# Wide attention: two PSUM banks for scores and P, two for V, and ScalarE copies of Q and K, in another order

## The diff under test

Q and K each get an SBUF buffer (`raw`), filled by a new ScalarE copy; VectorE reads it instead of PSUM, and TensorE waits for the copy instead of for VectorE. Scores and P get two banks of their own, V another two. All four compute engines get another order, and some pieces another distance: on TensorE scores go from 3 to 2 behind and V from 2 to 3, on VectorE the row sum goes from 3 to 4.

```diff
--- before.py
+++ after.py
@@ -1356,6 +1356,7 @@
         rot = [sb(f"rot{n}", [P, 2, 2, QUADS, P]) for n in range(2)]
         cross = [sb(f"cross{n}", [P, 2, QUADS, P]) for n in range(2)]
         whole = [sb(f"whole{n}", [P, 2, 2, QUADS, P]) for n in range(2)]
+        raw = [sb(f"raw{n}", [P, 2, QUADS, P]) for n in range(2)]
         later_keys = sb("later_keys", [P, QUADS, SEQ])
         v_sb = sb("v", [P, 2, 2, PAIRS, D1])
         sd = sb("sd", [P, 2, H1, SEQ])
@@ -1370,11 +1371,12 @@
         rest_st = sb("rest_st", [P, 2, GROUP, 6])
 
         ps_qk = ps("ps_qk", [P, 2, 512])
-        ps_svt = ps("ps_svt", [P, 4, 512])
+        ps_sp = ps("ps_sp", [P, 2, 512])
+        ps_v = ps("ps_v", [P, 2, 512])
         ps_o = ps("ps_o", [P, 2, GROUP, P])
-        scores_ps = ps_svt[:, :, 0:QUADS * SEQ]
-        v_ps = ps_svt[:, 0:2].rearrange("p b (n d) -> p b n d", d=D1)
-        pt_ps = ps_svt[:, 2:4].rearrange("p b (n t) -> p (b n) t", t=P)
+        scores_ps = ps_sp[:].rearrange("p a (b c) -> p b a c", b=2)
+        v_ps = ps_v[:].rearrange("p b (n d) -> p b n d", d=D1)
+        pt_ps = ps_sp[:].rearrange("p b (n t) -> p (b n) t", t=P)
 
         newton, from_halves = sem("newton"), sem("from_halves")
         near_sems, mid_sems, far_sems, last_sems = ([sem(f"{part}_{n}") for n in ("sums", "ready", "newton")]
@@ -1382,6 +1384,7 @@
         weighed, paired, combined = sem("weighed"), sem("paired"), sem("combined")
         xn_ready, xt_made, xt_ready = sem("xn_ready"), sem("xt_made"), sem("xt_ready")
         qk_made = [sem("q_made"), sem("k_made")]
+        raw_kept = [sem("q_kept"), sem("k_kept")]
         crossed = [sem("q_crossed"), sem("k_crossed")]
         rotated = [sem("q_rotated"), sem("k_rotated")]
         moved = [[sem(f"{m}_moved{n}") for n in range(2)] for m in "qk"]
@@ -1481,9 +1484,9 @@
                 pool.tensor_tensor(chosen[:, 0], chosen[:, 0], chosen[:, 1], ALU.add).then_inc(paired, 1)
 
             def step(i, u):
-                for stage, behind in ((rotate(1), 2), (divide, 4), (add_bias, 5), (rotate(0), 1), (subtract_max, 3),
+                for stage, behind in ((rotate(1), 2), (subtract_max, 3), (divide, 4), (add_bias, 5), (rotate(0), 1),
                                       (own_product, 6)):
-                    if stage is subtract_max and isinstance(i, int):
+                    if stage is own_product and isinstance(i, int):
                         for g in weighed_in(i):
                             pair_up(g)
                     if has(i - behind, NT):
@@ -1509,9 +1512,9 @@
                     if n == 0:
                         pe.wait_ge(xt_ready, t + 1)
                         if late(t, 1):
-                            pe.wait_ge(crossed[1], t)
+                            pe.wait_ge(raw_kept[1], t)
                     else:
-                        pe.wait_ge(crossed[0], t + 1)
+                        pe.wait_ge(raw_kept[0], t + 1)
                     weight = (k.l1_wq, k.l1_wk)[n]
                     for half in range(2):
                         for j in range(QUADS):
@@ -1522,16 +1525,17 @@
 
             def project_v(i, t, v):
                 if late(t, 1):
-                    pe.wait_ge(s_taken, t)
+                    pe.wait_ge(v_ready, t)
                 for b in range(2):
                     for half in range(2):
-                        mm = pe.matmul(ps_svt[half * SEQ:(half + 1) * SEQ, b], xt[:, v, b * SEQ:(b + 1) * SEQ],
+                        mm = pe.matmul(ps_v[half * SEQ:(half + 1) * SEQ, b], xt[:, v, b * SEQ:(b + 1) * SEQ],
                                        k.l1_wv[:, half], start=True, stop=True)
                 mm.then_inc(v_made, 1)
 
             def scores(i, t, v):
                 pe.wait_ge(moved[0][v % 2], 16 * PIECES + 8 * PIECES * (t - v % 2))
-                pe.wait_ge(v_ready, t + 1)
+                if late(t, 1):
+                    pe.wait_ge(s_taken, t)
                 if late(t, 2):
                     pe.wait_ge(pt_ready, t - 1)
                 pe.wait_ge(moved[1][v % 2], 16 * PIECES + 8 * PIECES * (t - v % 2))
@@ -1541,7 +1545,7 @@
                         of = slice(h % 2 * D1, (h % 2 + 1) * D1)
                         for b in range(2):
                             rows = slice(b * SEQ, (b + 1) * SEQ)
-                            mm = pe.matmul(scores_ps[rows, h, j * SEQ:(j + 1) * SEQ], whole[0][of, v % 2, h // 2, j, rows],
+                            mm = pe.matmul(scores_ps[rows, h // 2, h % 2, j * SEQ:(j + 1) * SEQ], whole[0][of, v % 2, h // 2, j, rows],
                                            whole[1][of, v % 2, h // 2, j, rows], start=True, stop=True)
                 mm.then_inc(s_made, 1)
 
@@ -1556,6 +1560,7 @@
 
             def values(i, t, v):
                 pe.wait_ge(pt_ready, t + 1)
+                pe.wait_ge(v_ready, t + 1)
                 if late(t, 1):
                     pe.wait_ge(x_added, t)
                 if has(i, NT):
@@ -1579,8 +1584,8 @@
                 mm.then_inc(y_made, 1)
 
             def step(i, u):
-                for stage, behind in ((project(0), 1), (out_project, 5), (x_transpose, 0), (scores, 3), (project(1), 1),
-                                      (p_transpose, 4), (project_v, 2), (values, 4)):
+                for stage, behind in ((project(0), 1), (out_project, 5), (project(1), 1), (x_transpose, 0), (p_transpose, 4),
+                                      (project_v, 3), (scores, 2), (values, 4)):
                     if has(i - behind, NT):
                         stage(i, i - behind, (u - behind) % 4)
 
@@ -1593,6 +1598,14 @@
                     act.wait_ge(xt_made, t - 1)
                 act.activation(xn[:, v % 2], k.x_res[:, t], ACT.Identity, scale=k.ln_scale[:, bass.ds(t, 1)],
                                bias=k.ln_shift[:, bass.ds(t, 1)]).then_inc(xn_ready, 1)
+
+            def keep_raw(n):
+                def stage(t, v):
+                    act.wait_ge(qk_made[n], t + 1)
+                    if late(t, 1):
+                        act.wait_ge(crossed[n], t)
+                    act.copy(raw[n][:].rearrange("p f j t -> p f (j t)"), ps_qk[:]).then_inc(raw_kept[n], 1)
+                return stage
 
             def x_copy(t, v):
                 act.wait_ge(xt_made, t + 1)
@@ -1641,11 +1654,12 @@
                     act.wait_ge(far_sems[2], SCALED)
                 if isinstance(i, int) and i == GROUP * BOUNDS[3] - 1:
                     act.wait_ge(last_sems[2], SCALED)
-                for stage, behind in ((o_copy, 5), (v_copy, 3), (normalise, 0), (x_copy, 0), (p_copy, 4), (exponential, 3)):
-                    if stage is p_copy and isinstance(i, int):
+                for stage, behind in ((o_copy, 5), (keep_raw(0), 1), (normalise, 0), (exponential, 3), (keep_raw(1), 1),
+                                      (x_copy, 0), (p_copy, 4), (v_copy, 3)):
+                    if stage is exponential and isinstance(i, int):
                         for g in weighed_in(i):
                             weigh(g)
-                    if stage is exponential and isinstance(i, int):
+                    if stage is v_copy and isinstance(i, int):
                         for g in loaded_in(i):
                             act.wait_ge(combined, g - k.choice_bufs)
                             load_choices(act, k, g)
@@ -1658,14 +1672,14 @@
         def _(dve):
             def rotate(n):
                 def stage(t, v):
-                    dve.wait_ge(qk_made[n], t + 1)
+                    dve.wait_ge(raw_kept[n], t + 1)
                     if late(t, 1):
                         dve.wait_ge(rotated[n], t)
                     if late(t, 2):
                         dve.wait_ge(moved[n][v % 2], 8 * PIECES * (t - v % 2))
-                    src = ps_qk[:].rearrange("p f (j t) -> p f j t", t=P)
+                    src = raw[n]
                     dve.tensor_tensor(rot[n][:, v % 2].rearrange("p f j t -> p (f j) t"),
-                                      src.rearrange("p f j t -> p (f j) t"), bc(k.cos[:], 1, 2 * QUADS), ALU.mult)
+                                      src[:].rearrange("p f j t -> p (f j) t"), bc(k.cos[:], 1, 2 * QUADS), ALU.mult)
                     dve.tensor_tensor(cross[n][:, 0], src[:, 1], bc(k.neg_sin[:], 1, QUADS), ALU.mult)
                     dve.tensor_tensor(cross[n][:, 1], src[:, 0], bc(k.sin[:], 1, QUADS), ALU.mult)\
                         .then_inc(crossed[n], 1)
@@ -1675,8 +1689,9 @@
                 dve.wait_ge(s_made, t + 1)
                 if late(t, 2):
                     dve.wait_ge(pt_made, t - 1)
-                dve.tensor_tensor(sd[:, v].rearrange("p (h j) s -> p h (j s)", h=4), scores_ps,
-                                  bc(later_keys[:].rearrange("p j s -> p (j s)"), 1, 4), ALU.add).then_inc(s_taken, 1)
+                dve.tensor_tensor(sd[:, v].rearrange("p (b a j) s -> p b a (j s)", b=2, a=2), scores_ps,
```

(8 more changed lines are left out.)

## What the kernel has to compute

```python
q, k, v = split_heads(x @ Wq), split_heads(x @ Wk), split_heads(x @ Wv)
q, k = apply_rope(q), apply_rope(k)          # pairs: x1*cos - x2*sin, x1*sin + x2*cos
sim = jnp.einsum('bid,bjd->bij', q, k) * scale
sim = jnp.where(causal[None], sim, -jnp.inf)
attn = jax.nn.softmax(sim, axis=-1)
out = jnp.einsum('bij,bjd->bid', attn, v)
...
return out @ Wo + bo
```

## Baseline

| what | us |
|---|---|
| median of 3 runs (1818.46 to 1820.56) | 1819.02 |
| the profiled execution's own time | 1821.34 |
| its span | 1819.5 |
| PE busy | 1600.0 (88%) |
| DVE busy | 1429.1 (79%) |
| POOL busy | 1410.0 (77%) |
| ACT busy | 955.4 (53%) |
| 1300 to 1350 us, in the wide stage: PE, DVE, POOL, ACT busy of 50 | 49.83, 43.26, 42.42, 20.01 |

### One profiled run, no edit

How to read it: one execution, slowest core, us unless ns; L and a number is a source line. 1 busy time by engine, 2 the same in 40 slices (tenths; PEclk the granted TensorE clock), 3 DMA queues, 4 the chain that set the end, 5 groups by cost and what they waited for, 6 DMA issues and landing times. The chain is left out here.

```text
span 1819.5 us, 63420 instructions
## 1 busy us (share of the span) xinstructions
PE 1600.0 (88%) x24717; PEld 1344.4 (74%) x24719; DVE 1429.1 (79%) x3215; ACT 955.4 (53%) x2012; POOL 1410.0 (77%) x1270
## 2 busy tenths in 40 slices
PE   4999999999998455799999999999999679829886
PEld 2888888777777454688888788888888459728776
DVE  6988888888885852888998998888888475678775
ACT  3788888778773413255455444444444271036554
POOL 3887787988895544899899999888888437677776
PEclk9999999999998766899999999999999878959999
DMA  9000050000000312544544334343343137452222
GB/s 257 18 10 6 8 194 15 20 17 17 16 14 1 110 50 84 129 113 111 127 120 110 94 96 99 96 98 97 97 98 97 33 117 220 130 177 81 75 76 57
DMA packets 155077, 154.08 MB, mean 85 GB/s; under 512 B 37246, under 2 KB 106944, under 8 KB 154160
## 3 DMA queue, kind: packets, MB, share of 16 engines
q1 hardware_dynamic: 128912, 125.14, 25.5%
q0 software_dynamic: 6704, 15.61, 2.9%
q10 hardware_dynamic: 19312, 11.48, 2.4%
HBM read 58.77 MB, written 26.71 MB: 47 GB/s over the span
## 5 line engine op out<-in xcount | busy, mean ns | idle before, releaser
L1452 POOL TENSOR_TENSOR wa_rot<-wa_rot,wa_cross 128x1024 f32<-128x1024 f32 x128 | 306.9, 2397 | 43.9 <-DVE wa_cross L1670 42.9
L417 POOL TENSOR_TENSOR choice<-choice,sa_mx 128x1024 f32<-128x1024 f32 x128 | 245.4, 1917 | 77.1 <-DVE sa_mx L665 76.2
L1518 PE MATMUL wa_ps_qk<-wa_xt,l_w 128*128 128x128 f32 x2048 | 269.0, 286 | 16.6 <-DVE wa_cross L1670 13.8
L1518 PEld LDWEIGHTS wa_ps_qk<-wa_xt,l_w 128*128 128x128 f32 x2048 | 244.5, 196 | 29.5 <-DVE wa_cross L1670 12.3
L1667 DVE TENSOR_TENSOR wa_rot<-wa_ps_qk,cos 128x1024 f32<-128x1024 f32 x128 | 155.6, 1216 | 36.7 <-PE wa_ps_qk L1518 36.6
L1617 ACT COPY wa_pt<-wa_ps_svt 128x1024 f32<-128x1024 f32 x64 | 64.9, 1015 | 219.4 <-PE wa_ps_svt L1554 219.4
L665 DVE TENSOR_REDUCE sa_mx<-choice 128x16 f32<-128x1024 f32 x128 | 154.7, 1209 | 0.0
L1458 POOL TENSOR_TENSOR wa_sd<-wa_sd,wa_mx 128x1024 f32<-128x1024 f32 x64 | 121.9, 1904 | 33.3 <-DVE wa_mx L1683 32.9
L545 PEld LDWEIGHTS sa_ps_o<-sa_vbd,sa_pt 128*64 128x64 f32 x4096 | 135.8, 138 | 11.5 <-issue 8.0
L545 PE MATMUL sa_ps_o<-sa_vbd,sa_pt 128*64 128x18 f32 x4096 | 140.0, 211 | 1.8 <-DVE sa_o L694 1.8
L534 PE MATMUL sa_ps_st<-ident,choice 128*128 128x128 f32 x1024 | 135.7, 275 | 4.4 <-ACT choice L606 1.5
(11 more groups left out here) (317 smaller groups left out, 4058.6 us busy)
## 6 DMA issues: line engine op xcount, KB each, us to landing
wa_whole<-wa_rot SPq DMA_DIRECT2D x1024, 64.0 KB, 2.0
choice_dram<-sa_zero_rows SPq DMA_DIRECT2D x32, 256.0 KB, 3.3
choice<-choice_dram ACTq DMA_DIRECT2D x22, 256.0 KB, 3.8
x_res<-in_x_dram SPq DMA_DIRECT2D x16, 256.0 KB, 6.5
sa_ctx_t<-in_ctx_t_dram SPq DMA_DIRECT2D x64, 64.0 KB, 1.8
c_index<-in_index_dram SPq DMA_DIRECT2D x2, 2048.0 KB, 7.7
xn_dram<-choice SPq DMA_DIRECT2D x16, 256.0 KB, 3.0
cs_ctx_t<-in_ctx_t_dram SPq DMA_DIRECT2D x16, 256.0 KB, 2.9
```

The source lines that it names most:

```text
L417: pool.tensor_tensor(sd[:, v % 4], sd[:, v % 4], mx[:, v % 4].unsqueeze(2).to_broadcast([P, H0, SEQ]), ALU.subtract).then_inc(sub_ready, 1)
L1452: pool.tensor_tensor(rot[n][:, v % 2], rot[n][:, v % 2], cross[n][:], ALU.add)\
L1518: mm = pe.matmul(ps_qk[:, half, j * P:(j + 1) * P], weight[:, half, j], xt[:, v], start=True, stop=True)
```

## Forecast, written ahead of the run

The prediction took TensorE as the limit of the wide attention stage, at 10.78 us a tile. Its terms summed as 1819 - 7 - 2 - 6 + 13 + 18 - 5 = 1830 us, range 1807 to 1849.

## Measured

The edit cost 13.9% of the run time.

| | before | after |
|---|---|---|
| median of 4 runs, us | 1819.79 (1818.46 to 1822.68) | 2073.6 (2071.88 to 2078.45) |
| span of the profiled execution, us | 1819.5 | 2071.5 |
| its granted TensorE clock | 0.944 | 0.911 |
| first to last group of scores, us | 745.0 to 1430.4: 685.4 | 748.1 to 1682.0: 933.9 |
| VectorE busy, us | 1429.1 | 1666.0 |

The ratio is 1.139 (95% interval 1.1362 to 1.1418): slower by 254 us. (Ratios leave out a run that is over 1.5% above the fastest of its kernel; that is one run in this document, one of 2068.25 us.) The stretch between the first and the last scores alone is 248.5 us longer, so nearly all of it lies in the middle of the wide stage, 14.8 us a tile where it was 10.9.

What follows compares the result with a forecast made beforehand.

Steps and rivals of the forecast that it cites:

- strongest other side: Buffers absorb group work and the queue's wait, TensorE stays gapless: 1819 - 15 = 1804 us; faster by over 0.2% got 0.27.
- TensorE is the limit: Wide attention stage: K projection returns after 10.78 us with hardly an idle moment; every matmul stays, so this floor stays.
- ScalarE has room for them on average: Two added ScalarE copies of 128x1024, about 1.0 us each, fit; only waits inside the tile and stage ends can change.
- 7 us less at the end, 2 at the start: Ends of the wide stage: scores one step earlier shorten the final serial chain by 7 us, the first tiles by 2.
- 13 us for scores that come too soon behind the moves: Mid-stage: K's last piece, moved by one queue, lands after TensorE wants it; about 0.2 us a tile, 13 us.
- 18 us less 5 for the group work between the tiles: Twelve groups: weighting delays P's copy 0.85 us, statistics and adding delay the mask 1.1; 18 us, 5 overlapping the queue's wait.

## Review

### Why the prediction was wrong

The forecast was 1830 us, within 1807 to 1849; 2073.6 us were measured. It gave "slower" a chance of 0.60, and that came, but for none of its reasons, which is luck. Its own strongest other side, 1804 us, lay outside its range.

The main cause of the 254 us is that VectorE now multiplies Q and K out of SBUF, by tables that are in SBUF too. A VectorE operation with two SBUF inputs and an operation of GpSimd take turns. With the input's place as the only difference (VectorE read the projections' weights, which lie in SBUF, instead of Q and K in PSUM; no copies, no other order), the kernel before took 2037.45 us instead of 1822.14: 215 of the 254 us. In its timeline a GpSimd subtraction of 1.90 us that began inside a VectorE product took 2.81 us, and the next VectorE product, of 0.68 us, took 2.39 us and ended 0.55 us after the subtraction. This agrees with the Trainium skill, page "SBUF — State Buffer", section "SBUF: two separate sides", which says that VectorE and GpSimd share a pair of ports under an exclusive lock, that a VectorE operation with two SBUF inputs takes it against a GpSimd operation that reads SBUF, and that "the other fully blocks".

The kernel before had already shown it. VectorE's adding of the expert layer's groups has two SBUF inputs; it runs 15 times in the stage, and each time an operation of GpSimd that began inside it was longer by 0.37 to 0.46 us than the median of its line (2.37 us for the rotation's sum, 0.46 us for the small product):

```profile
724.06 0.68 DVE L1712 TENSOR_TENSOR x_res<-x_res,choice 128x512 f32<-128x512 f32 x1
...
724.22 2.75 POOL L1452 TENSOR_TENSOR wa_rot<-wa_rot,wa_cross 128x1024 f32<-128x1024 f32 x1 [2.74 <-DVE wa_cross L1670]
...
1002.67 0.78 DVE L1712 TENSOR_TENSOR x_res<-x_res,choice 128x512 f32<-128x512 f32 x1
1002.86 0.90 POOL L1476 TENSOR_TENSOR wa_own_prod<-x_res,l_wc 128x128 f32<-128x128 f32 x1
```

Point by point:

- **TensorE is the limit, and as the change keeps every matmul its 10.78 us a tile stay the floor.** The floor was read rightly; that the kernel would stay on it was not. TensorE was busy 199.36 of 200 us between 1200 and 1400 us before, and 163.65 of 200 after.
- **"ScalarE has room for them on average. What can change is waits inside the tile, and the ends of the stage." This is the step that failed.** It took every operation's duration over from before. The copies did cost about 1.0 us each (1007 ns) and ScalarE had room. But the diff also moved an input of 384 VectorE operations from PSUM to SBUF, and the sum had no term for that. VectorE's busy time rose by 236.9 us and GpSimd's by 156.6 us, with no work added to either. With VectorE at 43.26 and GpSimd at 42.42 of 50 us before, neither had room for it. With the source alone moved, the stretch from the first to the last group of scores went from 685.4 to 897.1 us (753.3 to 1650.4); with ScalarE's copies in the old order it was 904.9. So beside the turns the copies and their handoff add next to nothing, 2041 us beside 2037. What they cost without the turns, in an order made for them, no run shows.
- **7 us less at the end, 2 at the start.** Neither came. From the last K projection's start to the end of the last output projection it was 38.4 us before (1410.78 to 1449.15) and 42.3 after (1660.08 to 1702.33). From the first transpose to the first scores it was 28.0 us and is 29.3.
- **13 us for scores that come too soon behind the moves.** After the change TensorE waited 9.8 us for the moves, 7 times. In a kernel with 14.8 us a tile the queue has far more room than the sum assumed, so this neither confirms nor refutes the term.
- **18 us less 5 for the group work between the tiles.** The wait named, transposes behind the division, is the largest of all, 134.6 us; but 47.8 us of it lie between 1200 and 1600 us, and the last group was added at 1223 us. What it waits for is the division, which takes 2713 ns in the mean instead of 1904. The term can't be read out of these runs.
- **The code of TensorE had no term.** The new order makes the stretch ahead of TensorE's loop 114 instructions longer (counted in the program; no trace shows it). By the blocks of 256 that the last section names, the loop of about 1586 instructions touched seven before and eight after. Before, no code was fetched inside the loop; after, it was fetched in seven of the fourteen rounds, nine packets each, with a wait of 4.6 to 5.1 us. With the code moved by 128 instructions (seven blocks again) the fetching stopped and the stretch of the scores fell from 933.9 to 911.0 us: 23 us. The 128 instructions cost 18.4 us themselves, so that the kernel took 2069.34 us.
- **The clock, also without a term.** Between 1200 and 1400 us the granted clock was 1.00 before and is 0.93: behind many of its longer waits TensorE ran for some microseconds at the lower of its two levels, 1.2 instead of 2.4 GHz. Eight transposes took 1.97 us behind a wait of 3.00 us (granted clock 0.57 from 1363 to 1367 us), and 1.09 us behind one of 0.81 us (1.00 from 1335 to 1340 us), but also 1.09 us behind one of 3.17 us. It isn't what made the 215 us: with the source alone moved the granted clock between 1200 and 1400 us was 0.99. What it costs in the whole change no run prices.

### What to carry to other kernels

When a change moves an operand from PSUM to SBUF, or back, look at what the other engines do meanwhile. In a stage in which VectorE and GpSimd were both busy about 85% of the time (43.26 and 42.42 of 50 us), a VectorE operation with one input in PSUM ran beside GpSimd, and the same operation with both in SBUF took turns with it: one meeting of the two cost 0.9 us on GpSimd and 1.7 us on VectorE here. If a bank has to be freed sooner, an operation with one input can do it (the copy on ScalarE took 1.0 us); what VectorE then reads needs a partner that is not in SBUF, which no run here tried, or GpSimd's work has to be kept out of the way: with most of its sums and its division left out, the kernel with the copies took 1935 instead of 2041 us. An order and the handoffs it was written for belong together: undoing the copies under the new order gave 1972 us, not the 1820 of before.

### What the runs showed of the hardware that was not expected

- Durations in the profile hold the wait for the turn. The two engines' operations showed the wait for the turn neither as idle time nor with a releaser, only as longer bars: 2.39 us for a product of 0.68, 2.81 us for a subtraction of 1.90. It looks like slow operations; the two levels in one line of the trace (677 minimum, 1350 median, 2833 maximum for the first sine product) give it away.
- VectorE operations with a single SBUF input (row sum, maximum, 1.21 to 1.22 us) or with one in PSUM (mask, 1.21 us) kept their times in all eight kernels (1.19 to 1.23 us), and with VectorE reading Q and K from PSUM GpSimd's subtraction and division stayed within 1.89 to 1.92 us.
- A loop's place in the program can cost: over seven blocks of 256 instructions it ran without fetching, over eight it fetched nine packets in each of seven of its fourteen rounds, with waits of up to 5.1 us on TensorE that carry no releaser. The Trainium skill, page "Runtime: NRT & Kernel Launch", section "Instruction fetch mechanics", gives TensorE's instruction memory as 2048 instructions refilled in blocks of 256; an estimate from that page is that eight blocks fill it whole. The counts here agree with it, by one loop at three places (18 packets in the stage with seven blocks, 80 with eight), but why half of the rounds fetched nothing stays open.
